# Expert slots written out instead of looped, and a slot table from ten batches made in eight parts

**Trace summary.** How to read it: one execution, slowest core, us unless ns; L and a number is a source line. 1 busy time by engine, 2 the same in 40 slices (tenths; PEclk the granted TensorE clock), 3 DMA queues, 4 the chain that set the end, 5 groups by cost and what they waited for, 6 DMA issues and landing times. The chain is left out here.

```text
span 415.7 us, 9758 instructions
## 1 busy us (share of the span) xinstructions
PE 378.5 (91%) x2315; PEld 297.8 (72%) x2316; DVE 313.5 (75%) x1400; ACT 226.4 (54%) x577; POOL 250.5 (60%) x305
## 2 busy tenths in 40 slices
PE   5579989999999999886999999999999999999980
PEld 4346667777777777665678888878888787878860
DVE  3298989999999988876498877776767777776750
ACT  3357767778878888533645444445444444445420
POOL 5179757888888887765745845454545454454430
PEclk9969989999999999967699999999999999999985
DMA  9902112222232111020101211111111111111100
GB/s 231 312 15 65 51 34 71 80 91 91 83 98 88 60 54 36 28 69 29 48 26 54 64 51 54 41 54 39 47 51 60 52 39 48 39 48 35 39 19 6
DMA packets 36883, 25.96 MB, mean 62 GB/s; under 512 B 4711, under 2 KB 34792, under 8 KB 36848
## 3 DMA queue, kind: packets, MB, share of 16 engines
q1 hardware_dynamic: 31840, 16.69, 14.9%
q0 software_dynamic: 4192, 8.66, 6.0%
q10 hardware_dynamic: 816, 0.20, 0.3%
HBM read 16.40 MB, written 9.33 MB: 62 GB/s over the span
## 5 line engine op out<-in xcount | busy, mean ns | idle before, releaser
L512 POOL DMA_INDIRECT out_dram<-outb,rowin x67 | 67.9, 1014 | 96.0 <-DVE outb L1136 72.5
L1117 DVE TENSOR_TENSOR hl<-bank,hh 128x512 fp32r<-128x512 f32 x67 | 46.3, 691 | 49.0 <-ACT hh L659 48.8
L1380 PE MATMUL bank<-wds,hh 128*128 x268 | 73.0, 324 | 1.0 <-DVE outb L1136 1.0
L441 POOL DMA_INDIRECT sorted_rows<-row,place x64 | 62.9, 983 | 17.4 <-issue 16.0
L1329 PE MATMUL bank<-wguh,yh 128*128 x134 | 65.6, 490 | 0.0
L1125 DVE SCALAR_TENSOR_TENSOR hid<-act_g,rowin,bank 128x256 f32<-128x256 f32 x134 | 57.8, 472 | 2.1 <-PE bank L1331 2.0
L653 ACT ACTIVATE act_g<-bank 128x512 f32<-128x512 f32 x67 | 40.0, 598 | 34.6 <-PE bank L1331 34.6
L648 ACT ACTIVATE yh<-bank 128x128 fp32r<-128x128 f32 x67 | 18.5, 277 | 72.6 <-PE bank L1342 72.6
L1380 PEld LDWEIGHTS bank<-wds,hh 128*128 128x128 f32 x268 | 51.2, 191 | 4.2 <-issue 1.2
L1330 PE MATMUL bank<-wgul,yh 128*128 x134 | 54.0, 403 | 0.0
L1331 PE MATMUL bank<-wguh,yl 128*128 x134 | 54.0, 403 | 0.0
(11 more groups left out here) (164 smaller groups left out, 858.4 us busy)
## 6 DMA issues: line engine op xcount, KB each, us to landing
rowin<-sorted_rows SPq DMA_DIRECT2D x67, 68.0 KB, 1.8
xin<-in_L_attn_x_dram SPq DMA_DIRECT2D x16, 256.0 KB, 2.7
xres<-in_L_attn_x_dram SPq DMA_DIRECT2D x16, 256.0 KB
out_dram<-outb,rowin POOLq DMA_INDIRECT x67, 2.3
wgu<-in_L_ffn_gate_w_dram SPq DMA_DIRECT2D x4, 256.0 KB, 6.3
wgu<-in_L_ffn_up_w_dram SPq DMA_DIRECT2D x4, 256.0 KB, 6.0
wd<-in_L_ffn_down_w_dram SPq DMA_DIRECT2D x4, 256.0 KB, 6.2
sorted_rows<-row,place POOLq DMA_INDIRECT x64
```

The source lines that it names most:

```text
L441: nc.gpsimd.indirect_dma_start(out=scratch, out_offset=bass.IndirectOffsetOnAxis(ap=place[n.buf][:, i:i + 1], axis=0), in_=row[n.buf][:, i ...
L512: nc.gpsimd.indirect_dma_start(out=out_d.rearrange("b s d -> (b s) d"), out_offset=bass.IndirectOffsetOnAxis(ap=rowin[s.buf][:, TOKEN:TOKE ...
L1117: nc.vector.tensor_tensor(hl[n.buf % 2][:, :], ps_ht[:, :], hh[n.buf % 2][:, :].bitcast(F32), ALU.subtract).then_inc(hl_done, 1)
L1380: last = nc.tensor.matmul(ps_out[:, 0:2 * D], hi, wdc, start=c == 0, stop=c == NC - 1)
```

**Old kernel.**

| | before |
|---|---|
| median of 3 | 416.21 us |
| profiled execution, its own time | 417.78 us |
| its span | 415.7 us |
| PE / VectorE / ScalarE / GpSimd busy | 378.5 / 313.5 / 226.4 / 250.5 us |

**Computes.**

```
def attn(x, W):                                   # x (16, 512, 128), W (128, 384)
    q, k, v = split(einsum('bsd,df->bsf', x, W), 3, axis=-1)
    scores = triu(einsum('bqd,bkd->bqk', q, k) / sqrt(1))
    scores = where(scores == 0, -9e15, scores)
    return einsum('bqk,bkd->bqd', softmax(scores), v)

def ffn(x, macro_w, micro_w, gate_w, up_w, down_w):   # 4 groups of 2 experts, width 256
    xf = x.reshape(T, D)
    macro = top-1 of sigmoid(xf @ macro_w), divided by itself + 1e-9
    micro = both of sigmoid(einsum('td,gde->tge', xf, micro_w)), divided by their sum + 1e-9
    w = (macro[:, :, None] * micro).reshape(T, 8)     # so only one group of a token is not zero
    h = silu(einsum('td,edf->tef', xf, gate_w)) * einsum('td,edf->tef', xf, up_w)
    return einsum('te,tef,efd->td', w, h, down_w)

x = x + attn(layernorm(x), L0_attn_W)
return x + ffn(layernorm(x), ...)
```

**Modification.** The slots from 18 on are written out on every engine that used the loop for them (TensorE, VectorE, ScalarE, GpSimd), and with that two semaphore increments of GpSimd per slot go. The row loads on SyncE keep their loop. The first table is made of 10 batches, so it covers 37 slots and not 41. Its operations are the same, on smaller tables, but cut into eight parts: parts 0 to 3 stand at four places of VectorE's step 14, parts 4 to 7 at the same four places of step 15.

```
-    EARLY = 11
+    EARLY = 10
     FIRST = EARLY * S // P - (G - 1)              # 41 -> 37
...
         def expert_steps(eng, step, tail):
             for s in range(-1, TAIL_SLOTS):
                 step(Turn(R2, 0, s))
                 tail(s)
-            with eng.Fori(2, 8) as trip:
-                for r in range(R2):
-                    step(Turn(R2, trip, 2 + r))
-            for s in range(SLOTS - 1, SLOTS + 2):
+            for s in range(TAIL_SLOTS, SLOTS + 2):
                 step(Turn(R2, 0, s))
...
             def normalise(s):
...
-                end_waits(pool)
...
             def send(s):
                 pool.wait_ge(out_done, s.count(1, 1))
-                end_waits(pool)
...
-            with pool.Fori(2, 7) as trip:
-                for r in range(R2):
-                    normalise(Turn(R2, trip, R2 + r))
-                    send(Turn(R2, trip, R2 - AHEAD + r))
-            for s in range(8 * R2 - AHEAD, SLOTS):
+            for s in range(3 * R2 - AHEAD, SLOTS):
...
                     place_rows(k - 4)
-                if isinstance(k.trip, int) and k.off == EARLY + 4:
-                    first_ends()
+                if k.off in (EARLY + 4, EARLY + 5):
+                    first_part(4 * (k.off - EARLY - 4))
...
                     scale_logits(k - 3)
+                if k.off in (EARLY + 4, EARLY + 5):
+                    first_part(4 * (k.off - EARLY - 4) + 1)
...
                     stats2(k - 2)
+                if k.off in (EARLY + 4, EARLY + 5):
+                    first_part(4 * (k.off - EARLY - 4) + 2)
...
                     note_tokens(k - 2)
-                if isinstance(k.trip, int) and k.off == EARLY + 4:
-                    first_slots()
+                if k.off in (EARLY + 4, EARLY + 5):
+                    first_part(4 * (k.off - EARLY - 4) + 3)
...
+            # first_part(p) holds the operations of first_ends and first_slots in their order:
+            # 0: ends   1: fullhit   2: full   3: fullcum, fullskip   4: past1, room
+            # 5: pastskip1, roomleft, grp1   6: taken, rowsum1   7: slot_group, slot_row
```

More of the change, by code:

```diff
@@ L73, in preln_attention_moe_kernel @@
     TAIL_SLOTS = 18
-    assert B == 16 and NT == 4 and R1 * 5 + 1 == B and SLOTS == 67 and FIRST == 41
+    assert B == 16 and NT == 4 and R1 * 5 + 1 == B and SLOTS == 67 and FIRST == 37
     scratch = nc.dram_tensor("sorted_rows", [ROWS, RW], F32).ap()
@@ L214, in preln_attention_moe_kernel @@
         consts = sem("consts")
-        waits_passed = sem("waits_passed")
         wT_ready = sem("wT_ready")
@@ L293, in preln_attention_moe_kernel @@
         block = ctx.enter_context(nc.Block())
-        def end_waits(eng):
-            eng.sem_inc(waits_passed, 1)
         def attention_steps(step):
@@ L312, in expert_steps @@
                 tail(s)
-            with eng.Fori(2, 8) as trip:
-                for r in range(R2):
-                    step(Turn(R2, trip, 2 + r))
-            for s in range(SLOTS - 1, SLOTS + 2):
+            for s in range(TAIL_SLOTS, SLOTS + 2):
                 step(Turn(R2, 0, s))
         def slot_live(s, late):
-            return not isinstance(s.trip, int) or 0 <= s.off - late < SLOTS
+            return 0 <= s.off - late < SLOTS
         @block.sync
@@ new lines, in first_part @@
+            def first_part(part):
+                if part == 0:
+                    dve.wait_ge(end_ready, 1)
+                    dve.wait_ge(slots_numbered, 1)
+                    nc.vector.tensor_copy(ends[:, :], ps_end[0:1, :]).then_inc(first_table, 1)
+                if part == 1:
+                    first_after(1)
+                    nc.vector.tensor_tensor(fullhit[:, :, :], tileend[:, :, :], ends[:, :, None].to_broadcast([1, G, FIRST + G]),
+                                            ALU.is_le).then_inc(first_table, 1)
+                if part == 2:
+                    first_after(2)
+                    nc.vector.tensor_reduce(out=full[:, :], in_=fullhit[:, :, :], op=ALU.add, axis=AX.X).then_inc(first_table, 1)
+                if part == 3:
+                    first_after(3)
+                    nc.vector.tensor_tensor_scan(out=fullcum[:, :], data0=ones[0:1, 0:G], data1=full[:, :], initial=0.0,
+                                                 op0=ALU.mult, op1=ALU.add).then_inc(first_table, 1)
+                    nc.vector.tensor_scalar(fullskip[:, :], full[:, :], -float(P), float(REGION), ALU.mult,
+                                            ALU.add).then_inc(first_table, 1)
+                if part == 4:
+                    first_after(5)
+                    nc.vector.tensor_tensor(past1[:, :, :], slotno[:, :, :], fullcum[:, :, None].to_broadcast([1, G, FIRST]),
+                                            ALU.is_ge).then_inc(first_table, 1)
+                    nc.vector.tensor_tensor(room[:, :], full[:, :], fullcum[:, :], ALU.subtract).then_inc(first_table, 1)
+                if part == 5:
+                    first_after(6)
+                    nc.vector.tensor_tensor(pastskip1[:, :, :], past1[:, :, :],
+                                            fullskip[:, :, None].to_broadcast([1, G, FIRST]), ALU.mult).then_inc(first_table, 1)
+                    first_after(7)
+                    nc.vector.tensor_scalar(roomleft[:, :], room[:, :], float(FIRST), 0.0, ALU.add,
+                                            ALU.max).then_inc(first_table, 1)
+                    nc.vector.tensor_reduce(out=grp1[:, :], in_=past1[:, :, :].rearrange("p g s -> p s g"), op=ALU.add,
+                                            axis=AX.X).then_inc(first_table, 1)
+                if part == 6:
+                    first_after(9)
+                    nc.vector.tensor_tensor(taken[:, :], roomleft[:, :], full[:, :], ALU.min).then_inc(first_table, 1)
+                    nc.vector.tensor_reduce(out=rowsum1[:, :], in_=pastskip1[:, :, :].rearrange("p g s -> p s g"), op=ALU.add,
+                                            axis=AX.X).then_inc(first_table, 1)
+                if part == 7:
+                    first_after(12)
+                    nc.vector.tensor_scalar(slot_group[:, 0:FIRST], grp1[:, :], float(G - 1), None,
+                                            ALU.min).then_inc(first_table, 1)
+                    nc.vector.scalar_tensor_tensor(out=slot_row[:, 0:FIRST], in0=slotno[:, 0, :], scalar=float(P),
+                                                   in1=rowsum1[:, :], op0=ALU.mult, op1=ALU.add).then_inc(first_table, 1)
```

**Predicted.** TensorE was taken to set the pace in the slots, and VectorE's table to be on the path at attention's end. From 416.2 us, less 2.9 (loop), 1.7 (table) and 0.4 (clock), it predicted 411.2 us, range 408.7 to 413.4.

**After the run.** The kernel now needs 1.6% less time.

The changed kernel takes 408.28 us, the median of 4 runs (408.18 to 411.65), beside 416.06 us before (415.55 to 416.3): a ratio of 0.9842 with an interval of 0.98 to 0.9883. In a second set of runs, on another occasion, it took 408.91 us beside 415.98, a ratio of 0.9873 (0.9787 to 0.996).

What follows compares the result with a forecast made beforehand.

Steps and rivals of the forecast that it cites:

- A trip of eight slots carries 0.48 us extra, so six give 2.9 us.: Slot stage: a looped trip took 24.03 us against 23.55 at the written-out pace; writing out six trips returns 2.9 us.
- Nothing overlaps it, since every engine wraps at nearly the same slot.: Slot stage: TensorE, busy 49.41 of 50 us, hides none of the loop's extra, so all 2.9 us should return.
- The table is on the path; 2.8 us go, 1.1 of them show elsewhere, the clock gives 0.4: 2.1 us.: End of attention: removing VectorE's 2.8 us table block gains 1.7 us net, plus 0.4 us from a steadier clock.
- What VectorE gets in steps 14 and 15 it partly absorbs.: Attention steps 14 and 15: they receive 0.9 and 1.7 us of table work; about 1.1 us still shows.
- Row loads can start earlier, which is worth nothing.: Before the first slot: one batch less lets row loads start earlier, worth nothing, as the last steps' order holds it.
- The rival, written-out code that makes engines wait for instructions, 418.6 us.: Slot stage: 49 written-out slots wait 0.15 us each, 7.4 us against 5.0 gained; slower by over 0.2% had chance 0.03.

**Why the prediction was right in direction and 2.9 us short.**

The prediction was 411.2 us with a range of 408.7 to 413.4; measured are 408.28 us, 0.4 us below that range, and in a second set of runs 408.91, just inside. **The main cause of the measured gain is that the expert slots no longer run in a hardware loop: from slot 19 to slot 66 the changed kernel takes 137.28 to 137.99 us where the old one takes 141.23, 3.2 to 3.95 us less.** With only the slots written out the kernel took 410.95 us beside 415.98. The table, a step earlier and in eight parts, gave 1.2 to 2.2 us of the way to slot 0; with it alone the kernel took 413.14. The rest of the difference between the traces, 1.4 to 2.0 us at the start and 0.2 to 1.0 at the end, lies ahead of both changes and behind slot 66, and the prediction had no term for it.

Batch 10's row transposes, TensorE's 128x128 transposes of that batch's finished rows, stand ahead of all parts of the table and mark the start of the last attention steps here.

- *"A trip of eight slots carries 0.48 us extra, so six give 2.9 us."* That the loop costs time was right, but this term was mis-sized; it measured 3.2 to 3.95 us. Most of the miss is the pace: the written-out slots that gave 2.94 us stand early in the stage, and slots 5 to 15 take 29.4 to 29.6 us in the changed kernel too, while its pace from slot 19 on is 2.92 us. Eight slots at that pace are 23.36 us and not 23.55, which makes 1.1 us over six trips. The trip that was read was also no plain one: it holds the entry to the loop (a slot of 3.23 us) and only the first of the two long slots at a wrap (3.17, then 3.41 us). From slot 19 to 66 there are one entry, 0.3 us, and five wraps, 0.56 to 0.74 us each and 3.2 together; the other slots of the old loop were 0.01 us longer, 0.4 us in all.
- *"Nothing overlaps it, since every engine wraps at nearly the same slot."* Right in effect, but the wrap may not be all of it. With the loop on TensorE alone the two long slots of each trip were back at 3.16 and 3.36 us and the 47 slots took 139.75 us. So TensorE's own loop is some 2.4 us of the gain, and some 1.5 us are left for the other engines' loops. What the prediction did not see is that TensorE's looped code also does more: in the first two steps of a trip it reads the group number of an older slot from the table once more, 0.3 us each time, 81 reads in an execution against 67 written out. One of them stands right ahead of the longer idle time of each wrap. No run separates the two. The Trainium skill, "Advanced Engine Details and Errata", section Control Flow Timing, gives a compare-and-branch about 108 ns. The trace with the loop on TensorE alone shows more at a wrap: its first weight load behind the wrap comes 0.33 us late without a releaser, and the load behind the second read 0.59 us late.
- *"The table is on the path; 2.8 us go, 1.1 of them show elsewhere, the clock gives 0.4: 2.1 us."* About right in size: from batch 10's row transposes to slot 0 it took 50.44 us before and 48.24 and 49.25 after, 2.2 and 1.2 us less, and 48.25 with the table alone changed. But it is made of larger pieces that offset. Between the row transposes of successive batches the old kernel took 9.74, 9.97, 12.83 and 5.86 us in the last steps; with the table alone changed these were 10.42, 9.29, 9.08 and 7.59. So 0.7 us is paid where parts 0 to 3 stand, 4.4 us are gained in the next two, and 1.7 us given back in the last. There TensorE and VectorE wait for GpSimd, which scatters batch 12 (four indirect DMAs, some 5 us) before it makes the deviations of batch 14: VectorE stood 2.83 us for them. The clock has its part: in the old kernel it fell at the end of the table's pause and stood at 0.50 for 6.8 us, and the router matmuls took 1.85 us. With only the slots written out they took 1.03 behind the same pause of 1.92 us, the clock fell only 1.4 us behind the pause and for 3.4 us, and the third step took 11.34 instead of 12.83 us. So up to 1.5 us of those 4.4 go with the clock of one execution (0.8 of them came back in the last step, 6.70 instead of 5.86 us).
- *"What VectorE gets in steps 14 and 15 it partly absorbs."* Right only because the work is in parts. With the same ten-batch table in one piece at the end of step 14 the kernel took 411.44 us beside 408.91, TensorE waited 1.34 us for VectorE in the next step, and that step took 10.81 us instead of 9.29. To slot 0 it took 49.75 us, as with the table left where it was (49.61 with only the slots written out). So being a step earlier and 10% smaller was worth nothing that the traces show, and spreading 0.5 to 1.5 us.
- *"Row loads can start earlier, which is worth nothing."* Right for slot 0. Missed was that with 37 instead of 41 slots in the first table, slot 37 is the first whose load stands behind the writes of the pad rows (in the first trace SyncE issues these from 294.32 us and the load at 300.35): TensorE lost 0.6 us there in one trace of the changed kernel, nothing in the other, and 1.1 us with the table in one piece. With 41 slots the same place cost 0.2 us (slot 41, only the slots written out).
- *The rival, written-out code that makes engines wait for instructions, 418.6 us.* It did not happen: slots 19 to 66 ran at an even 2.92 us, and no run shows the 0.15 us a slot. With TensorE alone looped its slots between the wraps took 2.89 us; why these are 0.03 us shorter is open.
- *What the sum left out.* Between the traces of the old kernel and of the shorter changed execution, 2.0 us of the difference lie ahead of batch 10's row transposes and 1.0 us behind slot 66. At 56 us the old kernel's TensorE pauses 1.63 us, and the clock then falls from 1.00 to 0.78 in that execution:

```profile
56.35 0.18 PE L1168 MATMUL bank<-pick,before 128*128 128x16 f16 x1 [1.63 <-DVE pick L822]
```

```profile
56.00:60.00 4.00, 3.65 (x27) 3.59 (x28) 3.90 (x38) 3.57 (x11) 2.03 (x2) 0.78 0.03 10
```

In the changed kernel the same wait comes as two pauses of 0.99 and 0.72 us and the clock stays:

```profile
53.42 0.66 PE L1209 MATMUL bank<-ident,row 128*128 128x128 f32 x4 [0.99 <-DVE row L749]
...
56.55 0.18 PE L1164 MATMUL bank<-pick,before 128*128 128x16 f16 x1 [0.72 <-DVE pick L808]
```

```profile
56.00:60.00 4.00, 3.45 (x30) 3.25 (x31) 3.94 (x39) 3.46 (x11) 2.00 (x2) 1.00 0.04 12
```

Of eight traces, four have the one pause (the old kernel, only the slots written out, only the table changed, TensorE alone looped) and the clock fell in three of them; four have the two (both of the changed kernel, the table in one piece, and 14 extra matmuls in the last pause) and it fell in none. The third batch's row transposes start at 64.07 to 67.17 us in the first four and at 63.61 to 64.22 in the others. The two kinds part at 50 us, at a small operation of VectorE (128x4): in the four traces with two pauses it took 1.28 to 1.29 us beside an operation of GpSimd, in the four with one 0.15 to 0.16. This agrees with a share of 1 to 2 us of the surplus, but no run isolates it, and what tips the order at 50 us, the kernel's code or chance, stays open. The three traces in which the clock fell are the three with a loop on TensorE, whose start to batch 10's row transposes took 143.5 to 145.0 us against 141.5 to 142.5 in the other five, though neither loop nor table runs there; with three traces on one side this may be chance. The wide spread of the old kernel goes the same way: over 19 runs its shortest execution, 413.42 us, had a mean clock of 0.964 and its longest, 417.87, one of 0.948.

**What to carry to other kernels.**

Where one engine is busy throughout and sets the pace, price its loop by the start-to-start times over a whole trip, from behind one wrap to behind the next, and take the loop-free pace from a stretch with nothing else in it; here a wrap on that engine did not hide. Look also at what the looped code does that written-out code need not, such as reading a number again. A chain of small operations on the engine that others wait for is best cut into parts between other work: here, moving it a step earlier in one piece only moved the wait. After such a gain look at what ends the next wait (here GpSimd's scatters ahead of the last batch), since that decides how much is given back, and compare traces stretch by stretch when the clock falls in some executions and not in others.

**What the runs showed of the hardware that was not expected.**

VectorE can be held for a whole instruction of GpSimd. An operation of 128x4 that takes 0.16 us in the old kernel took 1.29 us in the changed one, because it met GpSimd's subtraction of weights as that began (50.17 and 50.16 us); in the old kernel it got through, and another operation, of 128x16, took 1.07 us behind a later sum on GpSimd. Other operations of VectorE ran beside GpSimd's: in the old kernel four began from 50.20 to 51.39 us, while GpSimd's ran from 50.20 to 51.49. VectorE's and GpSimd's timelines of the changed kernel:

```profile
50.17 1.29 DVE L687 TENSOR_SCALAR u<-negmax 128x4 f32<-128x4 f32 x1
```

```profile
50.16 1.28 POOL L487 TENSOR_TENSOR wds<-wd,wds 128x512 fp32r<-128x512 f32 x1
```

And of the old one:

```profile
50.20 0.16 DVE L701 TENSOR_SCALAR u<-negmax 128x4 f32<-128x4 f32 x1
...
52.86 1.07 DVE L809 TENSOR_TENSOR istop<-sig,top 128x16 f32<-128x16 f32 x1
```

```profile
52.63 1.27 POOL L465 TENSOR_TENSOR resid<-resid,xres 128x512 f32<-128x512 f32 x1
```

In all eight traces VectorE's operation and GpSimd's begin within 0.01 us of each other, so differences of some 10 ns go with which of TensorE's pauses grows. Where the clock fell behind the one long pause, the third batch's row transposes came at 65.6 to 67.2 us, where it stayed at 63.6 to 64.2. The Trainium skill, "SBUF — State Buffer", section "SBUF: two separate sides", says that the two engines share a port pair, which whichever starts first holds for its whole instruction; on VectorE's side that goes for operations in a perf mode that uses two ports and for those with two inputs in SBUF, the latter beside a GpSimd operation that reads SBUF. Both traces agree that the wait is for the whole instruction: the held operations end at 51.46 and 53.93 us, GpSimd's at 51.44 and 53.90. The second has two inputs; the mode of the first is in no row.

A second surprise: TensorE's slots inside its loop (2.87 to 2.92 us) were a little faster than written out (2.90 to 2.94), when the other engines had no loop. Reading one group number from the table into a TensorE register took 0.30 us in the median of 67 reads.
